# Four attention layers: first layer's values from weights, second query copy one normalisation sooner, first pairs' queries per head

**Profiler page.** The page is one execution under the profiler, slowest core; times in us unless marked ns, Lnnn a source line. Parts: engine busy times, 40 slices in busy tenths (PEclk is TensorE's granted clock), DMA queues, the critical chain, the costliest instruction groups (busy, mean ns, idle before and its releaser), DMA issues.

```text
span 705.6 us, 14735 instructions
## 1 busy us (share of the span) xinstructions
PE 642.4 (91%) x4585; PEld 394.0 (56%) x4585; DVE 486.2 (69%) x1172; ACT 413.1 (59%) x867; POOL 279.4 (40%) x463
## 2 busy tenths in 40 slices
PE   6899999988897899999889988988896999999997
PEld 2566666654593566666644833344553666666545
DVE  4688888846826888888465567862465888888433
ACT  4777777740225877777437137863426777677261
POOL 3455555651003455445247311210513545445151
PEclk9799999999998999999999999999998999999999
DMA  5570000000006000000000200000000000000000
GB/s 153 221 318 0 0 0 0 0 1 1 0 14 258 1 1 0 0 0 0 2 1 0 90 1 1 2 1 2 1 1 0 1 1 0 0 0 0 1 0 16
DMA packets 8205, 19.21 MB, mean 27 GB/s; under 512 B 2661, under 2 KB 4969, under 8 KB 7529
## 3 DMA queue, kind: packets, MB, share of 16 engines
q1 hardware_dynamic: 8168, 18.72, 7.2%
HBM read 18.46 MB, written 0.26 MB: 27 GB/s over the span
## 4 chain that ended last, share of the span: by engine, by line
PE 66%; DVE 14%; POOL 7%; issue 6%; ACT 3%; POOLq 1%; SPq 1%; DMA 1%; DVEq 0%
PE bank L513 10%; PE bank L568 10%; PE bank L588 7%; PE bank L559 5%; PE bank L560 5%; PE bank L997 4%; POOL prob L385 3%; PE bank L1002 3%; PE bank L596 3%; PE bank L1042 3%; PE bank L715 2%; POOL LQ L425 2%; DVE nmax L1367 2%; PE bank L1012 2%; PE bank L500 2%
## 5 line engine op out<-in xcount | busy, mean ns | idle before, releaser
L385 POOL TENSOR_SCALAR prob<-prob,prec 128x512 f32<-128x512 f32 x192 | 133.5, 696 | 173.8 <-DVE prec L1372 162.5
L1117 ACT ACTIVATE prob<-bank,nmax 128x512 f32<-128x512 f32 x192 | 132.1, 688 | 50.6 <-DVE nmax L1367 30.9
L568 PE MATMUL bank<-ident,prob 128*128 128x128 f32 x768 | 121.8, 282 | 9.6 <-POOL prob L385 7.5
L568 PEld LDWEIGHTS bank<-ident,prob 128*128 128x128 f32 x768 | 90.3, 143 | 57.6 <-issue 23.7
L1367 DVE TENSOR_REDUCE nmax<-bank 128x1 f32<-128x512 f32 x128 | 87.5, 684 | 26.8 <-PE bank L560 24.9
L588 PE MATMUL bank<-PT,V 128*64 128x256 f32 x768 | 94.1, 386 | 2.8 <-ACT V L1105 1.8
L559 PE MATMUL bank<-LK,TQ 128*128 (+1 forms) x192 | 75.6, 394 | 17.8 <-POOL LQ L425 15.2
L1377 DVE COPY PT<-bank 128x512 f32<-128x512 f32 x96 | 66.0, 688 | 26.6 <-PE bank L568 25.5
L500 PE MATMUL bank<-ones 128*128 128x512 f16 x284 | 74.7, 391 | 3.2 <-POOL g L344 1.5
L560 PE MATMUL bank<-LK,LQ 128*128 (+1 forms) x192 | 75.5, 393 | 0.0
L588 PEld LDWEIGHTS bank<-PT,V 128*64 128x64 f32 x768 | 50.9, 136 | 42.0 <-issue 21.4
(11 more groups left out here) (289 smaller groups left out, 1152.6 us busy)
## 6 DMA issues: line engine op xcount, KB each, us to landing
w<-in_w SPq DMA_DIRECT2D x2, 2048.0 KB, 13.2
wst<-in_wv SPq DMA_DIRECT2D x3, 512.0 KB, 5.5
wst<-in_wq SPq DMA_DIRECT2D x3, 512.0 KB, 3.5
wo<-in_wo SPq DMA_DIRECT2D x2, 512.0 KB, 9.9
wst<-in_wk SPq DMA_DIRECT2D x2, 512.0 KB, 4.4
wg<-in_wg SPq DMA_DIRECT2D x1, 1024.0 KB, 18.1
wu<-in_wu SPq DMA_DIRECT2D x1, 1024.0 KB, 20.1
wd<-in_wd SPq DMA_DIRECT2D x1, 1024.0 KB, 22.0
```

Of the source, the lines that this page charges most:

```text
L385: pool.tensor_scalar(prob[:, u % 4, :], prob[:, u % 4, :], prec[:, u:u + 1], 1.0, ALU.mult, ALU.mult).then_inc(s["s_pn"], 1)
L568: mm = pe.transpose(bank[T_BANK[u % 2]][:, kt * P:(kt + 1) * P], prob[:, u % 4, kt * P:(kt + 1) * P], ident[:])
L1117: act.activation(prob[:, u % 4, :], bank[S_BANK[u % 2]][:], ACT.Exp, bias=nmax[:, u:u + 1], scale=SCALES[a] if BIASED[a] else 1.0, accum_o ...
```

**Old kernel.**

| what | before |
|---|---|
| median time of 3 launches (range) | 705.76 us (705.4 to 707.56) |
| profiled execution: its time, its span | 707.39 us, 705.6 us |
| PE busy (matmul) | 642.4 us (91%) |
| DVE, ACT, POOL busy | 486.2 (69%), 413.1 (59%), 279.4 us (40%) |
| chain that ended last, by engine | PE 66%, DVE 14%, POOL 7%, issue 6%, ACT 3% |
| PE idle before L559 (scores), waiting for POOL `LQ` L425 | 15.2 us, 21 times, longest 3.7 |
| POOL copy L425, mean of one | 607 ns |
| ACT `TQ` L1112, DVE `LQ` L1357 in layer 1, median of one | 592 ns, 688 ns |
| mean granted TensorE clock, 220 to 224 us | 0.50 |
| mean granted TensorE clock, 57 to 142 us | 1.00 |

**Computes.**

```python
# layer 0 (x: 2 x 256 tokens of 128; ctx: 2 x 512 tokens of 128)
q = (query @ Wq + bq).reshape(Bq, Sq, NUM_HEAD, DIM)
v = (value @ Wv + bv).reshape(value.shape[0], value.shape[1], NUM_HEAD, DIM)
score = jnp.einsum('bqhd,bkhd->bhqk', q, v) / np.sqrt(DIM)
align = jax.nn.softmax(score, axis=-1)
context = jnp.einsum('bhqk,bkhd->bqhd', align, v)
out = jnp.concatenate([context, query], axis=2) @ Wfc + bfc
# layers 1 and 3: separate k and v, no bias on q, k, v
```

**Change tried.** Layer 0's values are projected from the weights and the context, as in the other layers; their bias is added where the heads' output is read out of its bank (`heads_out`). `fold` and its load are gone. The second head's query copy for the next pair is issued after unit 6, and the third split of weights of layer 1 after unit 7. In the first pair of a layer the queries of each head are projected twice, into both halves of a bank of its own (`T_BANK[0]` and `T_BANK[1]`), so that no copy follows.

```diff
+            def first_queries(a):
+                for hh in range(2):
+                    h, l = (W[:, Q_OFF + hh * HD:Q_OFF + (hh + 1) * HD] for W in (WH, WL))
+                    for k, (lhsT, rhs) in enumerate(((h, xh), (l, xh), (h, xl))):
+                        for half in range(2):
+                            mm = pe.matmul(bank[T_BANK[hh]][half * HD:(half + 1) * HD, :], lhsT, rhs[:], start=k == 0,
+                                           stop=k == 2, skip_group_check=True)
+                    mm.then_inc(s["s_q" if hh else "s_q0"], 1)
             def values(a, i, b):
                 for kt in range(KT):
-                    if a == 0:
-                        for hh in range(2):
-                            k = LK[:, bass.ds((i % 2) * (2 * B * SK) + (hh * B * SK + b * SK + kt * P), P)]
-                            mm = pe.matmul(bank[KV_BANK][:, kt * P + hh * HD:kt * P + (hh + 1) * HD], k, fold[:],
-                                           start=True, stop=True)
-                        ...
-                        continue
                     h, l = (W[:, bass.ds(i * P + V_OFF, P)] for W in (WH, WL))
...
-                    if more and u in (4, 7):
-                        copy_queries(a, i + 1, u // 7, "s_pn", units(a, i) + u + 1)
-                    if split and u in (1, 3, 6):
+                    if more and u in (4, 6):
+                        copy_queries(a, i + 1, u // 6, units(a, i) + u + 1)
+                    if split and u in (1, 3, 7):
...
-                if a != NARROW:
-                    before = {0: ("s_split", 1), 1: ("s_rs", LNS[2] + 1), 3: ("s_rs2", 1)}[a]
-                    for hh in range(2):
-                        copy_queries(a, 0, hh, *before)
...
-                if u in (0, 2):
-                    pe.wait_ge(s["s_qd"], n * 4 + 2 * hh + 2)
+                if u in (0, 2) and isinstance(i, int) and i == 0:
+                    pe.wait_ge(s["s_lq"], n * 2 + hh + 1)
+                elif u in (0, 2):
+                    pe.wait_ge(s["s_qd"], copied(a, i) + 2 * hh + 2)
...
-                queries(a, 0)
+                first_queries(a)
...
+            def first_queries_hi(a):
+                for hh in range(2):
+                    act.wait_ge(s["s_q" if hh else "s_q0"], WIDE[a] * (PAIRS if hh else 1) + 1)
+                    kw = dict(bias=qb[a][:, PAIRS + hh:PAIRS + hh + 1]) if BIASED[a] else dict(scale=SCALES[a])
+                    act.activation(TQ[:, hh * NTOK:(hh + 1) * NTOK], bank[T_BANK[hh]][:], ACT.Identity,
                                    **kw).then_inc(s["s_tq"], 1)
...
+            def first_queries_lo(a):
+                for hh in range(2):
+                    dve.wait_ge(s["s_tq"], WIDE[a] * PAIRS * 2 + hh + 1)
+                    at = slice(hh * NTOK, (hh + 1) * NTOK)
+                    scalar, op = (qb[a][:, PAIRS + hh:PAIRS + hh + 1], ALU.add) if BIASED[a] else (SCALES[a], ALU.mult)
+                    dve.scalar_tensor_tensor(out=LQ[:, at], in0=bank[T_BANK[hh]][:], scalar=scalar, in1=TQ[:, at], op0=op,
+                                             op1=ALU.subtract).then_inc(s["s_lq"], 1)
...
-                ins = dve.tensor_copy(dst, src)
+                if BIASED[a]:
+
+                    ins = dve.tensor_scalar(dst, src, kb[a][:, bass.ds(i, 1)], None, ALU.add)
+                else:
+                    ins = dve.tensor_copy(dst, src)
```

More of the change, by code:

```diff
@@ L76, in key_bank @@
             return bank[Q_BANK if isinstance(i, int) and i == 0 and b == 1 else KV_BANK]
-        def query_bank(i):
-            return bank[T_BANK[0] if isinstance(i, int) and i == 0 else Q_BANK]
         x = sb("x", [P, NT, C])
@@ L107, in flamingo_layers @@
         brow = [sb(f"brow{a}", [1, C]) for a in range(LAYERS)]
-        qb = {a: sb(f"qb{a}", [P, PAIRS if a == 0 else 1]) for a in (0, NARROW)}
+        qb = {a: sb(f"qb{a}", [P, PAIRS + 2 if a == 0 else 1]) for a in (0, NARROW)}
         kb = {a: sb(f"kb{a}", [P, PAIRS if a == 0 else 1]) for a in (0, NARROW)}
-        fold = sb("fold", [P, HD], F16)
         kone = sb("kone", [P, 1])
@@ L221, in PT_of @@
             return PT[b][:, hh] if hh < 2 else more_PT[b][:, hh - 2]
-        FIRST = [(kb[0][:], "kb0"), (qb[0][:], "qb0"), (fold[:], "fold"), (wx[:], "wx"), (brow[0][:], "brow0")]
+        FIRST = [(kb[0][:], "kb0"), (qb[0][:], "qb0"), (wx[:], "wx"), (brow[0][:], "brow0")]
         MISC = [(iota1[:], "iota1"), (gates[:], "gates"), (lng[:], "lng"), (lnb[:], "lnb"), (ln3[:], "ln3"),
@@ L236, in flamingo_layers @@
         names = """s_const s_hi0 s_ctxh s_ctxl s_split s_split0 s_tg s_x s_mv s_rs s_mv2 s_rs2 s_xn s_xn2 s_xt s_xc s_xh s_xl
-            s_k s_kh s_kl s_q s_tq s_lq s_qd s_v s_ve s_S s_max s_exp s_rc s_pn s_T s_tea s_ted s_PV s_ot s_op s_yb
+            s_k s_kh s_kl s_q s_tq s_q0 s_lq s_qd s_v s_ve s_S s_max s_exp s_rc s_pn s_T s_tea s_ted s_PV s_ot s_op s_yb
             s_lgt s_lgs s_ex s_pr s_prT s_slot s_slT s_oh s_og s_ga s_xgh s_xgl s_xg s_ogt s_ogc s_up s_h s_dn s_ys s_cb
@@ L278, in wide_pair_weights, with copied @@
             return parts
+        def copied(a, i):
+            return WIDE[a] * (PAIRS - 1) * 4 + (i - 1) * 4
         def units(a, i):
@@ L416, in split_first, with copy_queries @@
                 pool.tensor_tensor(lo, src, hi, ALU.subtract).then_inc(s["s_split"], 1)
-            def copy_queries(a, i, hh, s_before, n_before):
+            def copy_queries(a, i, hh, n_normalised):
                 r, o = slice(hh * HD, (hh + 1) * HD), slice((1 - hh) * HD, (2 - hh) * HD)
@@ L422, in copy_queries @@
                 pool.wait_ge(s["s_lq"], (WIDE[a] * PAIRS + i) * 2 + hh + 1)
-                pool.wait_ge(s[s_before], n_before)
+                pool.wait_ge(s["s_pn"], n_normalised)
                 for Q in (TQ, LQ):
                     pool.tensor_copy(Q[o, at], Q[r, at]).then_inc(s["s_qd"], 1)
-                pool.wait_ge(s["s_qd"], (WIDE[a] * PAIRS + i) * 4 + 2 * hh + 2)
+                pool.wait_ge(s["s_qd"], copied(a, i) + 2 * hh + 2)
             def pair(a, i, split, more):
@@ L433, in pair @@
                         split_first(3)
-                    if more and u in (4, 7):
-                        copy_queries(a, i + 1, u // 7, "s_pn", units(a, i) + u + 1)
-                    if split and u in (1, 3, 6):
+                    if more and u in (4, 6):
+                        copy_queries(a, i + 1, u // 6, units(a, i) + u + 1)
+                    if split and u in (1, 3, 7):
                         if u == 1:
                             pool.wait_ge(s["s_v"], (WIDE[a] * PAIRS + i) * B)
-                        split_pair(a + 1, i - 1, (1, 3, 6).index(u))
+                        split_pair(a + 1, i - 1, (1, 3, 7).index(u))
             chain = [0]
@@ L526, in queries @@
                 h, l = (W[:, bass.ds(i * P + Q_OFF, P)] for W in (WH, WL))
-                project(query_bank(i)[:], [(h, xh[:]), (l, xh[:]), (h, xl[:])], s["s_q"])
+                project(bank[Q_BANK][:], [(h, xh[:]), (l, xh[:]), (h, xl[:])], s["s_q"])
+            def first_queries(a):
[6 more added lines that the diff above has]
+                    mm.then_inc(s["s_q" if hh else "s_q0"], 1)
             def values(a, i, b):
                 for kt in range(KT):
-                    if a == 0:
-                        for hh in range(2):
-                            k = LK[:, bass.ds((i % 2) * (2 * B * SK) + (hh * B * SK + b * SK + kt * P), P)]
-                            mm = pe.matmul(bank[KV_BANK][:, kt * P + hh * HD:kt * P + (hh + 1) * HD], k, fold[:],
-                                           start=True, stop=True)
-                        if kt == KT - 1:
-                            mm.then_inc(s["s_v"], 1)
-                        continue
                     h, l = (W[:, bass.ds(i * P + V_OFF, P)] for W in (WH, WL))
@@ L1111, in queries_hi @@
                     kw = dict(bias=qb[a][r, bass.ds(i, 1)]) if BIASED[a] else dict(scale=SCALES[a])
-                    act.activation(TQ[r, bass.ds((i % 2) * (2 * NTOK) + hh * NTOK, NTOK)], query_bank(i)[r, :], ACT.Identity,
+                    act.activation(TQ[r, bass.ds((i % 2) * (2 * NTOK) + hh * NTOK, NTOK)], bank[Q_BANK][r, :], ACT.Identity,
+                                   **kw).then_inc(s["s_tq"], 1)
+            def first_queries_hi(a):
[3 more added lines that the diff above has]
+                    act.activation(TQ[:, hh * NTOK:(hh + 1) * NTOK], bank[T_BANK[hh]][:], ACT.Identity,
                                    **kw).then_inc(s["s_tq"], 1)
@@ L1223, in attention @@
                     token_copies(2 * a)
-                queries_hi(a, 0)
+                first_queries_hi(a)
                 exponentials(a, 0, 0)
@@ L1354, in queries_lo @@
                 at = bass.ds((i % 2) * (2 * NTOK) + hh * NTOK, NTOK)
-                src = query_bank(i)[r, :]
+                src = bank[Q_BANK][r, :]
                 scalar, op = (qb[a][r, bass.ds(i, 1)], ALU.add) if BIASED[a] else (SCALES[a], ALU.mult)
@@ L1489, in attention @@
```

(7 more changed lines are left out.)

**After the run.** Run time went down by 2.6%.

| what | before | after |
|---|---|---|
| median time (launches) | 706.66 us (4) | 688.64 us (4) |
| range of the launches | 705.40 to 707.72 us | 685.12 to 690.66 us |
| ratio after to before, 95% interval | | 0.974 (0.9691 to 0.979) |
| profiled execution: time, span | 707.39, 705.6 us | 690.66, 688.8 us |
| PE busy | 642.4 us (91%) | 637.7 us (93%) |

The account below looks back on a forecast made before the run. The prediction took TensorE to bound the pairs, busy 16.25 of each 17 us in layer 0. Its terms, 6.5 + 5 + 4 = 15.5 us, gave 690.3 us, with a range of 684.5 to 698.0.

Parts of the forecast that it names:

- layer 0's values from the weights: Layer 0's two value steps per pair: dropping the fold gains 1.0 us for each of eight pairs, less VectorE's share: 6.5 us.
- second copy after the seventh unit of a pair: Pair boundaries: the second head's scores no longer wait for its copy, 21 times 0.32 is 6.7 us, 5 taken.
- first pairs' queries per head: First pair of each of three layers: scores start 1.15 us earlier; 1.4 us a layer taken, 4 us in all.
- the copies fit ahead of the eighth normalisation: Pair boundary: copies should fit into the 1.07 us in which GpSimd stands still, so that normalisation hardly moves.
- the way to a slower kernel that was named: Late low part of second head's queries: two 0.6 us copies delay the eighth normalisation, 19 us lost, 714 us; slower 0.04.
- limited by issue: Layer 0's fold matmuls, each with another address: eight to next transposes 1.34 us, against 0.67 for layer 1's twelve value matmuls.
- 1.0 us for each of eight pairs: Layer 0's values: about 0.65 us gained at the pair boundary and 0.35 us at the pair's other value step.
- six matmuls of the first head at 0.22 us each: First pairs, queries to scores: with one ScalarE pass of 0.6, one VectorE of 0.7 and hand-overs, about 3.0 us, not 4.15.
- the chain of softmax would hide it: First pairs: TensorE may keep 2.4 GHz rather than 1.2, but the softmax chain behind binds; 1.4 us a layer taken.

**Why the prediction was right in sum and wrong in its terms.**

The forecast was 690.3 us with a range of 684.5 to 698.0; the median was 688.6. That the sum came out is luck in part: it was made of three terms, one too large by 2.8 us and two too small by some 4 each. By the stages of two traces (spans of 705.6 us before and 683.7 after) and by kernels that undo one part each:

| part | forecast | measured | how |
|---|---|---|---|
| layer 0's values from the weights | 6.5 us | 3.7 us | that part undone: layer 0's stage 116.2 in place of 112.6 |
| second copy after the seventh unit of a pair | 5 us | 9.1 us | that part undone: 2.1 + 3.3 + 3.7 in three layers |
| first pairs' queries per head | 4 us | about 8 us | layers 1 and 3: 1.8 each from query projection to first scores, 1.6 and 2.3 behind them; layer 0: 0.5 |

**The main cause.** The kernel became faster because TensorE, the engine that bounds it, lost gaps and stretches of low clock. The largest part is the second copy of the queries, issued one normalisation sooner (9.1 us in the stages); then the first pairs without copies (about 8 us, of them some 4 by the clock); the least is layer 0's values (3.7 us), which the forecast had put first.

**The second copy was a mis-sized term.** The forecast took the idle time of 0.32 us listed at each of 21 boundaries between pairs for the price of the wait, and then cut 6.7 us to 5. With the copy put back behind the eighth unit, the profile listed 21 waits of 6.6 us in all, and the stages grew by 9.1. At a boundary of layer 1 the scores followed the transposes after 0.96 us in place of 0.49, although only 0.30 us were listed as idle; the looped pairs of layers 1 and 3 went from 15.4 to 15.9 us. The idle time is counted from the modelled end of the last matmul, and matmuls in a row do not wait for that end: four transposes that are listed with 0.66 us were followed by the scores' matmul after 0.49. The price of a wait is the difference between starts. That the copies fit ahead of the eighth normalisation was right: at the boundary shown it waited 0.24 us for VectorE's reciprocal behind them, so the way to a slower kernel that was named did not open.

**Values of layer 0: right mechanism, wrong count.** The old kernel made them by eight matmuls with a stacked identity, the fold, at each of two places in a pair. The forecast read the fold as limited by issue, each matmul with another address. With the fold put back, eight matmuls held the engine for 1.24 and 1.16 us at the two places inside the hardware loop and for 0.24 us in the first pair, outside it; with their stationary operand at constant addresses the looped ones took 0.25 us at the second place, and the looped pair 15.62 us in place of 16.45. So the address is what costs. The step that failed was "1.0 us for each of eight pairs": only the six looped pairs have that cost, and the trace of before had shown it, with 0.24 us for the eight matmuls of the first pair (30.27 to 30.51). Outside the loop the twelve new matmuls are the slower ones (0.68 us for 0.24 in the first pair), and the last pair became 0.8 us longer. Per looped pair the change is worth 0.75 us and not 1.0: 0.35 at the first place (1.24 to 0.89) and 0.41 at the second (1.16 to 0.75). At the first place the transposes behind the values meet the normalisation, which ends at 70.70 us (70.01 + 0.69), and start at 70.83. Six times 0.75 less 0.8 is the 3.7 us of the stage.

The page "TensorE: Matmul & The Clock Gate" of the Trainium skill, section "Back-to-back issue gap", puts the floor for up to 64 columns at about 25 ns a matmul with hardware decode. The trace is near it outside the loop, 0.24 us for eight, 30 ns each.

**First pairs: two things missed.** The forecast took six matmuls of the first head at 0.22 us each, and a gain of 1.15 us in the distance from the query projection to the first scores. It was 1.8 us in layers 1 and 3 each (4.15 to 2.34 in layer 1): two projections into the two halves of a bank ran side by side, six matmuls in 0.67 us (208.61 to 209.28), so one head, projected twice, takes as long as both heads together did. The Trainium skill's page "TensorE: Matmul & The Clock Gate", section "The mechanism" of its part on row and column tiling, says that matmuls in different tiles of the array run concurrently; the trace agrees for two tiles of 64 columns. In layer 0 the distance shrank from 4.94 to 3.71 us, but these traces do not show it as a gain: the query projection began at 12.7 and 12.5 us in place of 11.3, since the key projection ahead of it had waited 1.8 and 1.3 us for the split of the weights in place of 0.3, and the first scores began at 16.45 and 16.18 in place of 16.26. In two other kernels with the same first pair it began at 11.6 and 11.9 us, so it varies from one execution to the next.

The second thing missed was the clock. The forecast held that the chain of softmax would hide it, taking only 1.4 us a layer in all. With nothing changed but fourteen matmuls on constants in place of two during the copies, the old kernel's clock stayed at 1.00 in the first pairs of layers 1 and 3, the time from first scores to first values product fell by 4.4 us over the three layers, and the median fell from 707.4 to 703.1 us, ratio 0.9917 (0.988 to 0.9953). So about half of what the first pairs gained is clock. In layer 1 the engine stood idle for 2.9 us before the clock fell; after the change it stands idle for 0.3 us at that place and the clock holds. In layer 0 it still fell behind the first scores, in both executions of the changed kernel.

**What the parts and the medians leave open.** The three parts add up to 21 us and the spans differ by 21.9. The rest lies in layer 0, where the values and the copy together are worth 6.9 us (119.5 to 112.6), while each undone alone costs 3.7 and 2.1. The medians differ by 18 us only, since the span of 683.7 us is that of one of the quicker launches. The changed kernel's eight launches spread from 685 to 691 us, and the four slower ones have the lower granted clock, 0.980 to 0.987 against 0.988 to 0.995. The two profiled ones are 5.1 us apart: 3.3 us in the last expert stage, where the slower one had 6.8 us at half clock, and 1.6 us in the stage ahead of layer 3, where its clock from 336 to 356 us was 0.83 against 0.91. What brings these stretches about was not settled.

**What to carry to other kernels.**

Price a wait on TensorE by the distance between starts, with and without it, and not by the idle time listed: here 0.30 us listed were 0.47. Count a cost that comes from addresses held in registers only in the pairs of the hardware loop, and look at the unrolled first pass for the same instructions without it. Where TensorE idles for some microseconds ahead of a busy stretch, try both to shorten the gap and to fill it with matmuls on constants: here the stretch behind it paid too, 1.6 and 2.3 us in two layers.

**What the runs showed of the hardware that was not expected.**

- In the hardware loop each fold matmul, with an address of its own that depended on the loop's counter, had one register operation, listed with 32 to 51 ns. Eight such matmuls of 64 columns took 1.16 and 1.24 us to the next instruction, eight with constant addresses in the same loop 0.25.
- Two fp16 projections of 512 columns into the two 64-partition halves of one bank ran at the same time: four were listed with 0.62 us, where two full-width ones took 0.61.
- The granted clock was 0.50 for 6.8 us while TensorE was busy all the time (5.00 of 5.00 us in the stretch shown), in one execution and not in another of the same kernel, at a cost of 3.3 us. Ahead of the fall the engine had stood idle for 0.94 us and, later, 0.25 us; what caused it no run here shows.
